# The first layer's experts turned round: inner units on partitions, 512 rows as columns

## The diff under test

One expert and 512 rows at a time, in 36 steps: the shared expert first, then the eight, over four blocks of 512 rows. The weights are now the stationary operand and the rows of x the moving one, so that the hidden units come out on partitions, which is the form that the down matmuls want: the three transposes and the copy out of PSUM go. The router's two factors now lie along the columns. They are turned by TensorE, written to DRAM, and read back for each expert as two rows of 2048 values, each spread over all 128 partitions (2 MB an expert, two buffers, in storage of AW and VW). VectorE multiplies both halves by them out of PSUM, ScalarE takes the Silu in place, and GpSimd multiplies the two halves. The high half of x is copied by ScalarE in `front(0)`, the low half is made by GpSimd per block. X is updated in blocks of 512 rows in the last four steps. Long runs of removed lines are cut; they are in the functions above.

```diff
@@ -256,8 +254,10 @@
         w3_hi, w3_split, x3_hi, x3_split = sem("w3_hi"), sem("w3_split"), sem("x3_hi"), sem("x3_split")
         w2_halves, x2_hi, x2_halves = sem("w2_halves"), sem("x2_hi"), sem("x2_halves")
         up_halves, t_split = sem("up_halves"), sem("t_split")
-        t_in, t_up, t_act, t_mul, t_tr, t_ev, t_out, t_upd = (sem(n) for n in (
-            "t_in", "t_up", "t_act", "t_mul", "t_tr", "t_ev", "t_out", "t_upd"))
+        t_up, t_act, t_mul, t_out, t_upd = (sem(n) for n in ("t_up", "t_act", "t_mul", "t_out", "t_upd"))
+        x0_hi, sw_made, sw_turned, sw_copied, sw_written = (sem(n) for n in ("x0_hi", "sw_made", "sw_turned", "sw_copied", "sw_written"))
+        sw_in = [sem(f"sw_in{k}") for k in range(2)]
+        t_gs, t_hw, t_prod, t_down = (sem(n) for n in ("t_gs", "t_hw", "t_prod", "t_down"))
         xres_done, bms_made = sem("xres_done"), sem("bms_made")
         bar_made, un_made, un_turned, uns_blank, uns_ready, down_scaled = (
             sem("bar_made"), sem("un_made"), sem("un_turned"), sem("uns_blank"), sem("uns_ready"), sem("down_scaled"))
@@ -265,6 +265,7 @@
         block = ctx.enter_context(nc.Block())
 
         VB3 = VB[:, :, :].rearrange("p j n -> p (j n)")
+        VW2 = VW[:, :, :, :].rearrange("p b c d -> p (b c d)")
 
         def gview(l):
             return G[:, 0:B * HEADS[l] * KEYS[l]].rearrange("p (b h k) -> p b h k", b=B, k=KEYS[l])
@@ -374,6 +375,29 @@
         def value_bank(u):
 
             return 6 if u % 2 == 0 else 0
+
+        ORDER0 = (2, 3, 0, 1)
+        STEPS0 = EB * B
+
+        def step0(n):
+
+            return (n // B - 1) % EB, ORDER0[n % B]
+
+        def hidden0(n):
+
+            return PR[:, n % 4, 0:S]
+
+        def scales0(k, a, b):
+
+            if k == 0:
+                flat, at0 = VW2, a * NTOK + b * S
+            elif a == 0:
+                flat, at0 = AW, b * S
+            elif b < 2:
+                flat, at0 = AW, NTOK + b * S
+            else:
+                flat, at0 = VW2, 2 * NTOK + (b - 2) * S
+            return flat[:, at0:at0 + S]
 
         def values_made(l):
 
@@ -460,11 +484,33 @@
                         sp.dma_start(RW[:, k, b * TPB:(b + 1) * TPB, 0:D],
                                      made[l].rearrange("(k t p) d -> p k t d", p=P, k=2)[:, k, b * TPB:(b + 1) * TPB, :]).then_inc(y_back[b], 16)
 
+            def scales_out_and_in():
+
+                flat = slots[3].rearrange("r c -> (r c)")[0:2 * P * P]
+                sp.wait_ge(sw_copied, 1)
+                sp.dma_start(flat.rearrange("(a p n) -> p a n", a=2, n=P), QTB[:, :, :]).then_inc(sw_written, 16)
+                sp.wait_ge(sw_written, 16)
+                rows = flat.rearrange("(a e n) -> a e n", a=2, e=E)
+                for e in range(E):
+                    k = e % 2
+                    if e >= 2:
+                        sp.wait_ge(t_hw, B * (e - 1))
+                    for a in range(2):
+                        row = rows[a, e:e + 1, :]
+                        if k and a:
+                            sp.dma_start(AW[:, NTOK:NTOK + 2 * S], row[:, 0:2 * S].to_broadcast([P, 2 * S])).then_inc(sw_in[k], 16)
+                            sp.dma_start(VW2[:, 2 * NTOK:2 * NTOK + 2 * S], row[:, 2 * S:4 * S].to_broadcast([P, 2 * S])).then_inc(sw_in[k], 16)
+                        else:
+                            dst = AW[:, 0:NTOK] if k else VW2[:, a * NTOK:(a + 1) * NTOK]
+                            sp.dma_start(dst, row.to_broadcast([P, NTOK])).then_inc(sw_in[k], 16)
+
             for l in (1, 2):
 
                 sp.wait_ge(p_mm, PREP0[l])
                 sp.dma_start(AW[:, :], aw[l]).then_inc(aw_in[l], 16)
-            sp.wait_ge(t_upd, T)
+                if l == 1:
+                    scales_out_and_in()
+            sp.wait_ge(t_upd, B)
             sp.dma_start(FA[:, 0:F2["end"]], fw[2]).then_inc(fw_in[2], 16)
             sparse_experts(1)
             outputs_back(1)
@@ -542,7 +588,8 @@
             def project_values(l):
                 n0 = values_made(l)
                 if l == 1:
-                    pe.wait_ge(t_upd, T)
+                    pe.wait_ge(t_upd, 2)
+                    pe.wait_ge(t_hw, B * E)
                 if l == 2:
                     pe.wait_ge(xts_ready, E)
                     pe.wait_ge(e_mul, UP2)
@@ -715,8 +762,8 @@
                     pe.wait_ge(f_xn, T * l + (b + 1) * TPB)
                     if b >= 2:
                         pe.wait_ge(f_xta, B * l + b - 1)
-                        if l == 2:
-                            pe.wait_ge(x2_hi, b - 1)
+                        if l in (0, 2):
+                            pe.wait_ge(x2_hi if l else x0_hi, b - 1)
                     for j in range(TPB):
                         t = b * TPB + j
                         op = mm(PS[:, 4 + b % 2, j * P:(j + 1) * P], RW[:, 0, t, 0:D], ident, is_transpose=True, start=True, stop=True)
@@ -759,63 +806,55 @@
 
             def experts0():
                 pe.wait_ge(p_ev, values_made(1))
-                pe.wait_ge(r_done, 1)
                 pe.wait_ge(up_halves, 2)
-
-                def up(t, par, g):
...
-
+                pe.wait_ge(t_split, B)
+                pe.wait_ge(r_exp, 1)
+
+                def turn_scales():
+                    pe.wait_ge(sw_made, 1)
+                    for a in range(2):
+                        op = mm(PS[:, 4, a * P:(a + 1) * P], RT[:, 8 + a, :, :].rearrange("p t e -> p (t e)"), ident, is_transpose=True,
+                                start=True, stop=True)
+                    op.then_inc(sw_turned, 1)
+
+                def up(n):
+                    e, b = step0(n)
+                    q = n % 2
+                    if n - 2 < B:
+                        wait(pe, t_mul, n - 1)
+                    else:
+                        pe.wait_ge(t_hw, n - 1 - B)
+                    x_hi, x_lo = HI2[:, b * S:(b + 1) * S], XAL[:, b * S:(b + 1) * S]
                     for i in range(2):
-                        w = g * 768 + i * 384
-                        acc = PS[:, 2 * q + i, 0:384]
-                        mm(acc, XH[:, par, :], UH[:, w:w + 384], start=True, stop=False)
-                        mm(acc, XH[:, par, :], UL[:, w:w + 384], start=False, stop=False)
-                        op = mm(acc, XL[:, par, :], UH[:, w:w + 384], start=False, stop=True)
+                        w = (e // 3) * 768 + i * 384 + (e % 3) * P
+                        acc = PS[:, 2 * i + q, :]
+                        mm(acc, UH[:, w:w + P], x_hi, start=True, stop=False)
+                        mm(acc, UH[:, w:w + P], x_lo, start=False, stop=False)
+                        op = mm(acc, UL[:, w:w + P], x_hi, start=False, stop=True)
                     op.then_inc(t_up, 1)
 
-                def turn(t, par, g):
-                    n = t * 3 + g
...
-                    down(T - 1, 1, g)
+                def down(n):
+                    e, b = step0(n)
+                    if n < B:
+                        pe.wait_ge(t_mul, n + 1)
+                    else:
+                        pe.wait_ge(t_prod, n + 1 - B)
+                    if n == 0:
+                        pe.wait_ge(sw_copied, 1)
+                    for j in range(TPB):
+                        op = mm(PS[:, 4 + b, j * P:(j + 1) * P], hidden0(n)[:, j * P:(j + 1) * P],
+                                FA[:, F0["down"] + e * P:F0["down"] + (e + 1) * P],
+                                start=(n < B and j == 0), stop=(n >= STEPS0 - B), skip_group_check=True)
+                    op.then_inc(t_out if n >= STEPS0 - B else t_down, 1)
+
+                for n in range(STEPS0):
+                    up(n)
+                    if n == 0:
+                        turn_scales()
+                    if n >= 2:
+                        down(n - 2)
+                down(STEPS0 - 2)
+                down(STEPS0 - 1)
 
             def fallback():
                 pe.wait_ge(f_xta, B * 2)
@@ -1146,6 +1185,8 @@
                     o_square(T - 1, 1)
 
             def front(l):
+                if l == 0:
+                    act.wait_ge(slots_clear, 48)
                 if l == 3:
                     act.wait_ge(fw_in[3], 16)
                 for b in range(B):
@@ -1155,8 +1196,8 @@
                         A(dst, PS[:, 4 + b % 2, :], ACT.Identity, bias=beta, scale=gamma).then_inc(f_xta, 1)
                     else:
                         A(dst, PS[:, 4 + b % 2, :], ACT.Copy).then_inc(f_xta, 1)
-                    if l == 2:
-                        A(HI2[:, b * S:(b + 1) * S], PS[:, 4 + b % 2, :], ACT.Copy).then_inc(x2_hi, 1)
+                    if l in (0, 2):
+                        A(HI2[:, b * S:(b + 1) * S], PS[:, 4 + b % 2, :], ACT.Copy).then_inc(x2_hi if l else x0_hi, 1)
 
             def router(l):
 
@@ -1171,32 +1212,18 @@
                         A(RT[:, 0, :, :], RT[:, 0, :, :], ACT.Exp, scale=(1.0 if l == 1 else -1.0)).then_inc(r_exp, 1)
 
             def experts0():
-                def gate(t, par, g):
```

(97 more changed lines are left out.)

## The program it belongs to

```python
def _L0_ffn_ref(x, gate_w, w1, w2, w3, sw1, sw2, sw3, expert_bias):
    scores = jax.nn.sigmoid((xf @ gate_w.T).astype(jnp.float32))      # 2048 rows x 8 experts
    _, sel = jax.lax.top_k(scores + expert_bias[None, :], TOP_K)      # TOP_K = 2
    top_scores = jnp.take_along_axis(scores, sel, axis=1) * ROUTE_SCALE
    ...
    routed = (routed.astype(jnp.float32) * scores_sorted[:, None]).astype(x.dtype)
    for e in range(NUM_EXPERTS):                                      # 8, hidden size 128
        m = (expert_ids == e)[:, None]
        h = jax.nn.silu(routed @ w1[e].T) * (routed @ w3[e].T)
        out_r = out_r + jnp.where(m, h @ w2[e].T, jnp.zeros((), routed.dtype))
    shared = jax.nn.silu(xf @ sw1.T) * (xf @ sw3.T) @ sw2.T
    out_r = (out_r.astype(jnp.float32) * scores_sorted[:, None]).astype(x.dtype)
    out = shared.at[tok_idx].add(out_r)
```

## The kernel as it stood

| | |
|---|---|
| median of 3 runs | 982.8 us (981.29 to 985.54) |
| profiled execution | 982.42 us |
| its span | 980.6 us |
| PE busy | 859.1 us, 88% |
| DVE, ACT, POOL busy | 575.6, 449.9, 392.3 us |
| within 220 to 240 us of the span: PE, DVE, ACT, POOL busy | 20.00, 10.16, 13.36, 3.93 us; granted clock 1.00 |
| the same within 240 to 260 us | 20.00, 10.00, 13.06, 3.02 us; granted clock 1.00 |

### Profiler output for the unedited kernel

How to read it: one execution, slowest core, us unless ns; L and a number is a source line. 1 busy time by engine, 2 the same in 40 slices (tenths; PEclk the granted TensorE clock), 3 DMA queues, 4 the chain that set the end, 5 groups by cost and what they waited for, 6 DMA issues and landing times.

```text
span 980.6 us, 17048 instructions
## 1 busy us (share of the span) xinstructions
PE 859.1 (88%) x5354; PEld 679.1 (69%) x5373; DVE 575.6 (59%) x1427; ACT 449.9 (46%) x1094; POOL 392.3 (40%) x411
## 2 busy tenths in 40 slices
PE   5999999999988984989959998899899985799990
PEld 2668887799975762446737777577667764399990
DVE  3148886355524877332158999534388886455544
ACT  3555554666645540523535655322456641144430
POOL 2414444011111343746633556420434440567751
PEclk9799999999998997699979999899999996699996
DMA  8620000000004000114250000000200004221114
GB/s 294 197 86 1 0 1 1 1 0 0 1 1 161 1 1 5 52 50 143 81 162 1 1 0 1 0 2 0 71 27 1 1 12 129 30 32 31 45 36 140
DMA packets 32282, 44.13 MB, mean 45 GB/s; under 512 B 3826, under 2 KB 24596, under 8 KB 31458
## 3 DMA queue, kind: packets, MB, share of 16 engines
q1 hardware_dynamic: 27618, 35.38, 11.4%
q0 software_dynamic: 4608, 8.02, 3.4%
HBM read 29.61 MB, written 15.25 MB: 46 GB/s over the span
## 4 chain that ended last, share of the span: by engine, by line
PE 59%; issue 12%; DVE 10%; POOL 8%; ACT 6%; DMA 3%; SPq 0%; POOLq 0%; DVEq 0%; ACTq 0%
PE PS L648 8%; PE PS L617 5%; PE PS L943 5%; PE PS L568 3%; PE PS L797 3%; PE PS L626 3%; POOL slots L1478 3%; POOL PR L1362 2%; PE PS L490 2%; PE PS L878 2%; PE PS L927 2%; PE PS L533 2%; PE PS L926 2%; PE PS L928 2%; PE PS L776 2%
## 5 line engine op out<-in xcount | busy, mean ns | idle before, releaser
L1362 POOL TENSOR_TENSOR PR<-PR,RI 128x616 f32<-128x616 f32 (+1 forms) x112 | 137.0, 1223 | 224.9 <-DVE RI L1635 224.9
L648 PE MATMUL PS<-VW,PT 128*128 128x128 f32 (+5 forms) x1120 | 152.7, 284 | 15.2 <-ACT PT L1092 9.0
L648 PEld LDWEIGHTS PS<-VW,PT 128*128 128x128 f32 (+2 forms) x1120 | 135.1, 193 | 36.6 <-issue 12.1
L1607 DVE TENSOR_REDUCE MX<-PS 128x8 f32<-128x616 f32 (+1 forms) x112 | 88.8, 793 | 71.0 <-PE PS L617 63.2
L1092 ACT ACTIVATE PT<-PS 128x512 f32<-128x512 f32 x112 | 66.8, 596 | 126.2 <-PE PS L631 126.1
L617 PE MATMUL PS<-G,XTB 128*128 (+3 forms) x320 | 101.5, 441 | 0.0
L1624 DVE TENSOR_REDUCE RS<-PR 128x8 f32<-128x616 f32 (+1 forms) x112 | 88.8, 793 | 10.1 <-ACT PR L1106 6.4
L1989 DVE TENSOR_TENSOR HS<-PS,GS 128x384 f32<-128x384 f32 (+2 forms) x80 | 42.4, 530 | 87.2 <-ACT GS L1243 87.0
L1106 ACT ACTIVATE PR<-PR 128x616 f32<-128x616 f32 (+1 forms) x112 | 81.1, 724 | 25.8 <-DVE PR L1618 19.3
L617 PEld LDWEIGHTS PS<-G,XTB 128*128 128x128 f32 x320 | 56.4, 196 | 41.3 <-issue 40.4
L490 PE MATMUL PS<-FILL 128*128 128x512 bf16 x216 | 62.9, 438 | 13.7 <-DVE X L2011 9.3
(11 more groups left out here) (263 smaller groups left out, 1852.8 us busy)
## 6 DMA issues: line engine op xcount, KB each, us to landing
made<-XS SPq DMA_DIRECT2D x2, 2048.0 KB, 21.3
AW<-in_aw SPq DMA_DIRECT2D x2, 2048.0 KB, 7.7
RW<-made SPq DMA_DIRECT2D x16, 256.0 KB, 4.8
WS<-in_ew SPq DMA_DIRECT2D x8, 384.0 KB, 3.1
WK<-in_ew SPq DMA_DIRECT2D x3, 768.0 KB, 6.0
WG<-in_ew SPq DMA_DIRECT2D x3, 768.0 KB, 9.4
slots<-XS SPq DMA_DIRECT2D x1, 2064.0 KB, 14.3
XS<-slots SPq DMA_DIRECT2D x8, 258.0 KB, 3.0
```

The costliest lines, as they stand in the source:

```text
L648: op = mm(acc, PT[0:m, c, :], VW[0:m, batch_of(t), hf * 5 + c, :], start=(hf == 0 and c == 0), stop=end)
L1362: g.tensor_tensor(p, p, RI[:, q, :].unsqueeze(2).to_broadcast([P, 8, KEYS[l]]), ALU.mult).then_inc(prob_ready, 1)
L1607: v.tensor_reduce(mx, scored(q), AX.X, ALU.max).then_inc(max_ready, 1)
```

## Forecast, written ahead of the run

TensorE was taken to bound the expert stage: 84 us of steps plus 5.5 us make 89.5 us in place of 102.5 us, so 982.8 - 13 = 970 us. The range was 962 to 983 us.

## Timing with the edit

The edit saved 1.7% of the run time.

The kernel after takes 965.54 us (median of 4 runs, 962.56 to 967.97) against 982.04 us (median of 4 runs, 980.54 to 985.54) for the kernel before: 16.5 us less, ratio 0.9826 with a 95% interval of 0.9801 to 0.985. It is faster, by 1.7%.

What follows compares the result with a forecast made beforehand.

Steps and rivals of the forecast that it cites:

- What bounds the stage: Expert stage: TensorE busy without a gap at the full granted clock, 102.5 us; the value projection passes the gain on.
- The transposes: Groups of three experts: transposes hold 0.25 us each group; removing them from 48 groups saves 12 us, all on the path.
- Fewer, larger matmuls: Expert steps: same total columns in a quarter fewer gate and up matmuls, estimated to save 2 us.
- Stalls: Expert stage: 5.5 us added to the steps' 84 us, for the first factors' stall and the last four steps.
- the first factors' trip through DRAM: First routed expert: factors written and loaded by 191 us, shared steps end near 189 us, a stall of 2 to 3 us.
- the updates of X: Last four steps: updates and row statistics between their products add 2 to 3 us.
- filling and draining: Old expert stage: 4.5 us beyond the 98 us of its forty-eight groups.
- The time of their arrival: First factors: turned near 179 us, a write of 2.3 us and a load of 7.7 us bring them to 191 us.
- Later loads: Later experts' factors: some 10 us between a buffer's freeing and next use, against 7.7 us, so loads should just hide.
- The rival of the forecast: Factor loads: spreading rows at half speed takes 15 us an expert, kernel ends near 1010 us; slower given 0.10.
- GpSimd's product: Chain behind a step: product of 512 columns takes about 1.0 us and does not set the pace.
- The sum: Expert stage: 89.5 us in place of 102.5 us, 13 us saved.

## Looking back

### Why the prediction was right, and which of its terms were mis-sized

**The main cause.** The stage is TensorE's from end to end, and the gain is TensorE's transposes, 144 of 128 x 128. Taking them (and the copy behind them) out of the old kernel, with all else left as it was, so that the down matmuls read the products as they stand, shortened the stage from 102.5 to 87.5 us and the kernel to 966.37 us; putting 144 transposes back into the new kernel, where nothing needs them, lengthened each of 36 steps by 0.41 us, 15 us in all, and the kernel to 977.75 us. The new kernel's stage is 86.55 us and its time 965.54 us. So about 15 of the stage's 16.0 us are the transposes' own time. The forecast was 970 us for this reason, and 965.54 us were measured; but several of its terms were off, some of them against each other.

**What bounds the stage: right.** The prediction said that TensorE had no gap and the full granted clock, and that what leaves its stream leaves the time. The granted clock in the stage was 1.00 before and after. ScalarE's load fell by 42 us and GpSimd's rose by 27 us with no effect beside it. The gain was passed on whole: from the end of the stage to the first transposed tile of the next attention it was 299.40 - 280.28 = 19.1 us before and 281.54 - 262.52 = 19.0 us after (the row of the kernel before, then that of the kernel after):

```profile
299.40 0.45 PE L589 MATMUL PS<-CN,XN 128*128 128x128 f32 x1 [2.36 <-issue]
...
281.54 0.30 PE L636 MATMUL PS<-CN,XN 128*128 128x128 f32 x1 [2.36 <-issue]
```

**The transposes: mis-sized, 12 us for 15 us.** The prediction took 0.25 us for a group's three transposes, the distance from the first one's start to the next matmul's start. Removal of them shortened the group by 0.31 us. The rest lies ahead of them: the down matmuls held 0.66 us before the transposes and 0.58 us before the gate matmuls once the transposes were gone, and the prediction booked that part under the matmuls that stay. Why they hold longer there stays open. By the difference of whole groups and whole steps a transpose costs about 0.10 us in both kernels (0.31 / 3 and 0.41 / 4), though its row shows 0.27 us busy. The Trainium skill, Perfetto Trace Analysis, section "Per-instruction lifecycle: what the profiler-reported window actually captures", says that a matmul's reported start is that of its operand fetch and its end is modelled; this trace agrees, since 0.27 us of busy time stands against 0.10 us of added time.

**Fewer, larger matmuls: mis-sized, 2 us for 0.6 us.** The prediction gave 2 us to having 36 steps in place of 48 groups, an estimate with no row behind it. Steps of the new kernel are 36 x 2.29 = 82.4 us, groups of the old one without transposes 48 x 1.73 = 83.0 us. I then thought that each change between the two kinds of matmul has a fixed price. With the changes doubled the step took 2.28 us and the kernel 962.22 us, so it has none that can be measured. This error and that of the transposes nearly cancel in the steps, by luck: 84 us forecast, 82.4 us measured.

**Stalls: 5.5 us for 4.1 us, near by luck.** Forecast were 2 to 3 us for the first factors' trip through DRAM and 2 to 3 us for the updates of X among the last products. Four things are off.

- The 4.5 us of filling and draining that the prediction found in the old stage were put at nothing in the new one, without a reason, and its 5.5 us are a little more than the middle of its two terms (5 us). The 4.1 us measured hold everything: stalls, filling and draining.
- The first factors did stall TensorE. Loading them early shortened the stage by 1.4 us, less than the 2 to 3 us forecast: VectorE got them 2.8 us late, and half of that didn't reach the stage's end, as TensorE had other steps' matmuls to do meanwhile.
- The time of their arrival was no sum of its terms. 179 + 2.3 + 7.7 is 189.0 us and not 191 us, and the shared steps were to end near 189 us, so its own terms give no stall. Counted from the stage's start they give 11.25 us, where 13.0 us were measured (188.97 - 175.97): the write was issued 2.6 us after the start and not 1.25 us, and took 1.8 us and not 2.3 us; the second of the two loads was issued 0.4 us behind the first and took 8.2 us and not 7.7 us. The 191 us that it gave (13.25 us) came close by luck.
- The updates of X cost about 0.4 us and not 2 to 3 us. TensorE waited 1.4 us for the last product, but only that much of it was the update; the last steps before it kept their 2.29 us.

**Later loads: right.** The prediction gave each later expert's loads some 10 us between the freeing of a buffer and its next use, enough to hide them. From the issue of the third expert's loads, when their buffer was free, to its first use it was 10.2 us (195.66 to 205.82), and they landed within 7.6 us. The slowest load of all, one of the second expert's, took 12.0 us, but was issued at 182.40 us and its buffer first read at 197.29 us. The rival of the forecast, rows spread at half the speed of a plain load, isn't what happened: 1 MB landed in 4.7 to 6.1 us, and 2 MB of plain load in 8.0 us.

**GpSimd's product: 1.0 us forecast, 1.28 us measured**, off the path: a step gives it 2.29 us.

**The sum.** 13 us were forecast and 16.0 us measured in the stage (16.5 us between the medians): 3 us more from the transposes and 1.4 us more from the stalls, filling and draining, less 1.4 us from the larger matmuls.

### What to carry to other kernels

On a path that TensorE bounds, a layout in which each result comes out as the next matmul wants it is worth the transposes' own time, even if VectorE, GpSimd and DMA get more to do and small factors must be spread over all partitions; check that the spread rows are there in time, with two buffers and a step without factors (the shared expert here) in front. Price an instruction that shares TensorE with others by the difference of two whole periods with and without it, never by its busy row or by one start-to-start distance where the kind of matmul changes. And two experiments from opposite sides, the suspect removed from the old kernel and put back into the new one, settle what a long diff hides.

### What the runs showed of the hardware

VectorE's small operations on two SBUF operands stretched while GpSimd ran long products on SBUF. In the kernel before, GpSimd worked at that time too, but in operations of 0.29 to 0.60 us on 128 columns. The longest of the router's two-operand operations of 128 x 128 beside them has this row in the timeline, the others take 0.29 us:

```profile
169.64 0.34 DVE L1544 TENSOR_TENSOR RT<-RT,SM 128x128 f32<-128x128 f32 x1
```

In the kernel after, GpSimd makes the low half of x at that time, in four operations of about 1.27 us:

```profile
166.56 5.09 POOL L1426 TENSOR_TENSOR XAL<-XTA,HI 128x512 fp32r<-128x512 f32 x4
...
168.01 0.29 DVE L1719 TENSOR_REDUCE SM<-RT 128x16 f32<-128x128 f32 x1
...
168.34 0.91 DVE L1571 TENSOR_TENSOR RT<-RT,SM 128x128 f32<-128x128 f32 x1
...
169.28 1.24 DVE L1721 SCALAR_TENSOR_TENSOR RT<-RT,CN 128x128 f32<-128x128 f32 x1
```

The same operation takes 0.91 us, and the next 1.24 us, while the reduction with one operand between them stays at 0.29 us. The four two-operand operations that begin before GpSimd is through took 0.91 to 1.24 us. Once GpSimd is through, at 171.65 us, they are back at 0.29 us, but for the last product with 0.37 us. The router's chain, from its reciprocal to its last product, grew from 5.9 us (168.00 to 173.86) to 8.9 us (165.86 to 174.80). It cost nothing, as TensorE was still at the preparation of keys and values and turned the factors only at 177.50 us. The Trainium skill, SBUF — State Buffer, section "🔬 SBUF: two separate sides", says that a VectorE operation with two SBUF inputs and a GpSimd operation that reads SBUF hold one shared pair of ports in turn, each for its whole length. This trace agrees: two operands wait, one does not, and within the expert steps, where VectorE reads one operand from PSUM, its operations keep to 0.67 to 0.69 us beside GpSimd's 1.28 us.

GpSimd took longer for 512 columns (1.28 us) than for 616 or 624 (1.22 us), both products of two SBUF operands in float32. In the latter one operand repeats a value along the columns; whether that is the reason wasn't tried.
